# Decoder layer on one core: new orders at the joins between stages, and layer norms made by ACT on a sum of opposite sign

### What does this kernel compute?

```python
# x: (4, 256, 512), ctx: (4, 64, 512)
x = layernorm(x + self_attention(x))       # 32 heads of 16, rope, causal mask, out_w, out_b
x = layernorm(x + cross_attention(x, ctx)) # 32 heads of 128, 8 key/value heads, rms norm of q and k
x = layernorm(x + ffn(x))                  # base_w, base_b, and the two best of 8 low-rank experts
# layernorm(x) = (x - mean) / sqrt(var + 1e-5), no weights
```

### Which lines change?

It has five parts.

1. First norm. The low part of the output weights (`wos`) is made in four pieces in turns 26 to 29 of self-attention and no longer in one piece behind it. The first output products run between the last turns of self-attention, into other PSUM banks. ACT makes the normalized tile in two operations, `mean - ro` and then times `rstd`; DVE made it in one, and ACT copied it to `yacc`. The tile now has the opposite sign and goes straight to `yacc`; the factor of the keys (`wqk`) and later sums turn the sign back.
2. First group. Group 0 has its own order; the low parts of its output weights (`wxs`) and of its values (`vsp`) are made by DVE, before by POOL.
3. The other groups keep their order; the cut between two rounds of the loop lies two queries later.
4. Last group. Its values, outputs and turns stand in another order, and POOL's `base_low` and `wx_low` stand between its steps of the softmax.
5. Second and third norm. ACT makes both in two operations. Before, DVE made the second in one, and of the third POOL made the first six tiles and DVE the last two.

```diff
 # POOL
+                if i in WO_TURNS:                       # range(26, 30)
+                    k = i - WO_TURNS[0]
+                    pool.wait_ge(wo_hi, 1)
+                    minus(wos[:, 0, k], wos[:, 1, k], woraw[:, k]).then_inc(wo_lo, 1)
...
-            pool.wait_ge(wo_hi, 1)
-            minus(wos[:, 0], wos[:, 1], woraw[:]).then_inc(wo_lo, 1)
...
+            for t in range(NT):
+                rstd1(t)
+                if t + 2 < NT:
+                    biased_residual(t + 2)
+                if t in (3, 4):
+                    wq_low(t - 1, t - 1)
...
+            def first_attend():
+                wq_low(4, 0)
+                for j in range(3):
+                    query_rms(j)
+                    add_mask(j, j)
+                    less_max(j, j)
+                    if j < 2:
+                        wq_low(5 + j, 1 + j)
+                    over_sum(j, j)
+                query_rms(3)
+                add_mask(3, 3)
+                less_max(3, 3)
+                over_sum(3, 3)
+                wq_low(7, 3)
...
-                nc.gpsimd.tensor_tensor(yacc[:, t], x2c[:, t % 2], basebs[:], ALU.add).then_inc(f_bias, 1)
+                nc.gpsimd.tensor_tensor(yacc[:, t], basebs[:], x2c[:, t % 2], ALU.subtract).then_inc(f_bias, 1)
...
-                if t < POOL_FINALS:
-                    pool.wait_ge(h_rstd, t + 1)
-                    nc.gpsimd.tensor_scalar(fout[:, t], fo[:, t % 4], small[:, 208 + 2 * (t % 4):209 + 2 * (t % 4)],
-                                            rstd, ALU.subtract, ALU.mult).then_inc(h_out, 1)
 # ACT
+            def centred(dst, src, mean):
+                return nc.scalar.activation(dst, src, ACT.Identity, bias=mean, scale=-1.0)
+            def scaled(dst, src, factor):
+                return nc.scalar.activation(dst, src, ACT.Copy, scale=factor)
...
+            def norm1(t):
+                s = t % 2
+                act.wait_ge(o_stat, 2 * t + 2)
+                centred(x1d[:, s], ro[:, s], small[:, 140 + 2 * s:141 + 2 * s]).then_inc(o_cent, 1)
+                act.wait_ge(o_cent, t + 1)
+                act.wait_ge(o_rstd, t + 1)
+                scaled(yacc[:, t], x1d[:, s], col(RSTD1, t)).then_inc(x1_done, 1)
...
+            norm1(1)
+            a_copies(4)
+            a_copies(5)
+            a_parts(4)
+            x1_parts(0)
+            norm1(2)
+            a_copies(6)
+            x1_parts(1)
+            a_parts(5)
+            norm1(3)
...
+            def norm2(t):
+                s = t % 2
+                act.wait_ge(f_stat, 2 * t + 2)
+                centred(x2d[:, s], yacc[:, t], small[:, 156 + 2 * s:157 + 2 * s]).then_inc(f_cent, 1)
+                act.wait_ge(f_cent, t + 1)
+                act.wait_ge(f_rstd, t + 1)
+                if t >= 2:
+                    act.wait_ge(f_bias, t - 1)
+                scaled(x2c[:, s], x2d[:, s], col(RSTD2, t)).then_inc(f_x2, 1)
...
+            for t in range(NT):
+                mean = 208 + 2 * (t % 4)
+                act.wait_ge(h_stat, 2 * t + 2)
+                centred(fout[:, t], fo[:, t % 4], small[:, mean:mean + 1]).then_inc(h_cent, 1)
+                act.wait_ge(h_cent, t + 1)
+                act.wait_ge(h_rstd, t + 1)
+                scaled(fout[:, t], fout[:, t], small[:, 220 + t % 4:221 + t % 4]).then_inc(h_out, 1)
 # DVE
-            def layer1b(t, s):
-                dve.wait_ge(o_rstd, t + 1)
-                dve.wait_ge(y_init, t + 1)
-                nc.vector.tensor_scalar(x1c[:, s], ro[:, s], small[:, 140 + 2 * s:141 + 2 * s],
-                                        small[:, 64 + s:65 + s], ALU.subtract, ALU.mult).then_inc(x1_done, 1)
...
+            def first_wx_low(j):
+                dve.wait_ge(wx_hi, j + 1)
+                tt(wxs[:, j, 1], wxraw[:, j], wxs[:, j, 0].bitcast(F32), ALU.subtract).then_inc(wx_lo, 1)
+            def first_z_low():
+                dve.wait_ge(z_hi, 1)
+                tt(vsp[:, 1], VTx[:, 0], vsp[:, 0].bitcast(F32), ALU.subtract).then_inc(z_lo, 1)
 # PE
+            turn_max(NI - 1)
+            turned(NI - 2, 0)
+            values(NI - 3)
+            turn_att(0)
+            turned(NI - 2, 1)
+            turn_out(NI - 3)
+            turn_att(1)
+            turned(NI - 1, 0)
+            values(NI - 2)
+            pe.wait_ge(wo_lo, KC)
+            out_product(0)
+            turned(NI - 1, 1)
+            turn_out(NI - 2)
+            out_product(1)
+            turn_att(2)
             values(NI - 1)
+            turn_att(3)
...
-            pe.wait_ge(wo_lo, 1)
-            pe.wait_ge(s_exp, 4 * NI)
-            out_product(0, 0)
-            turn_out(NI - 1)
-            with pe.Fori(1, NT // 2) as u:
-                turn_att(2 * u, 0)
-                out_product(2 * u - 1, 1)
-                turn_x1(2 * u - 2, 0)
-                turn_att(2 * u + 1, 1)
-                out_product(2 * u, 0)
-                turn_x1(2 * u - 1, 1)
...
+            for t in range(4, NT):
+                out_product(t)
+                turn_x1(t - 2)
+                if t + 2 < NT:
+                    turn_att(t + 2)
...
+                values_out(g, 3)
+                values_out(g, 4)
+                turn_probs(g, 0, 0)
+                values_out(g, 5)
+                turn_probs(g, 1, 1)
+                values_out(g, 6)
+                values_out(g, 7)
+                turn_probs(g, 2, 0)
+                turn_probs(g, 3, 1)
```

More of the change, by code:

```diff
@@ L241, in decoder_layer, with col @@
         LOW_BANK = 3
-        POOL_FINALS = 6
+        def col(first, t):
+            return small[:, first + t:first + t + 1]
+        RSTD1, RSTD2, VAR2, VAR1 = 224, 232, 240, 248
         def y_bank(c):
@@ L473, in wq_low, with biased_residual, rstd1 @@
                 minus(wqs[:, j, 0], wqs[:, j, 1], wqraw[:, j]).then_inc(wq_lo, 1)
-            pool.wait_ge(wo_hi, 1)
-            minus(wos[:, 0], wos[:, 1], woraw[:]).then_inc(wo_lo, 1)
+            def biased_residual(t):
+                pool.wait_ge(d_xres[t % 2], 16 * (t // 2) + 16)
+                nc.gpsimd.tensor_tensor(xres[:, t % 2], xres[:, t % 2], outbs[:], ALU.add).then_inc(o_res, 1)
+            def rstd1(t):
+                pool.wait_ge(o_ve, t + 1)
+                nc.gpsimd.tensor_tensor(col(RSTD1, t), col(VAR1, t), mhalf[:, 0:1], ALU.pow).then_inc(o_rstd, 1)
+            pool.wait_ge(d_bias, 16)
+            biased_residual(0)
+            biased_residual(1)
             wq_low(0, 0)
             wq_low(1, 1)
[L480 to L487, removed]
+            for t in range(NT):
[4 more added lines that the diff above has]
+                    wq_low(t - 1, t - 1)
             def prob_of(j):
@@ L572, in last_attend @@
                 wx_low(h + 1, 1)
+                query_rms(h + 2)
+                add_mask(h + 2, 2)
+                wx_low(h + 2, 2)
+                less_max(h + 2, 2)
+                wx_low(h + 3, 3)
                 over_sum(h + 2, 2)
                 query_rms(h + 3)
-                wx_low(h + 2, 2)
+                base_low(0)
                 add_mask(h + 3, 3)
-                wx_low(h + 3, 3)
+                base_low(1)
                 less_max(h + 3, 3)
-                base_low(0)
+                base_low(2)
                 over_sum(h + 3, 3)
[L581 to L587, removed]
+                base_low(3)
+            def first_attend():
[12 more added lines that the diff above has]
+                wq_low(7, 3)
+            first_attend()
+            attend(1)
+            with pool.Fori(2, XG - 1) as g:
                 finish(g - 1)
@@ L722, in _ @@
             qk_copy(NT - 2, 1)
-            for k in range(1, NI + 2):
-                if k <= NI:
-                    shift_out(k - 1)
+            for k in range(1, NI):
+                shift_out(k - 1)
                 if k >= 2:
@@ L732, in _ @@
                     qk_copy(NT - 1, k - LAST_TURNS[0])
-                if k >= NI:
-                    if k == NI:
+                if k in (28, 29):
+                    if k == 28:
                         act.wait_ge(d_stk[3], NSTK)
[L736 to L758, removed]
+                    a_copies(k - 28)
+            shift_out(NI - 1)
+            exps(NI - 2, 0)
+            exps(NI - 2, 1)
+            a_parts(0)
+            exps(NI - 2, 2)
+            exps(NI - 2, 3)
+            a_parts(1)
+            a_copies(2)
+            for u in range(4):
+                exps(NI - 1, u)
+            a_copies(3)
+            a_parts(2)
+            act.wait_ge(pv, NI)
+            norm1(0)
+            a_parts(3)
+            norm1(1)
[8 more added lines that the diff above has]
+            norm1(3)
+            a_copies(7)
+            x1_parts(2)
+            a_parts(6)
+            norm1(4)
+            x1_parts(3)
+            a_parts(7)
+            norm1(5)
+            x1_parts(4)
+            norm1(6)
+            x1_parts(5)
+            norm1(7)
+            x1_parts(6)
+            x1_parts(7)
             def q_parts(g, j, nh):
```

(266 more changed lines are left out.)

369 lines of the change are left out of this document (115 added, 254 removed).

### What does the profiler show before the change?

How to read it: one execution, slowest core, us unless ns; L and a number is a source line. 1 busy time by engine, 2 the same in 40 slices (tenths; PEclk the granted TensorE clock), 3 DMA queues, 4 the chain that set the end, 5 groups by cost and what they waited for, 6 DMA issues and landing times.

```text
span 786.0 us, 12822 instructions
## 1 busy us (share of the span) xinstructions
PE 740.2 (94%) x4504; PEld 534.2 (68%) x4504; DVE 508.4 (65%) x845; ACT 396.1 (50%) x751; POOL 371.0 (47%) x347
## 2 busy tenths in 40 slices
PE   5899999999999788979999999999999999988995
PEld 4788875555555466657777777777777777766873
DVE  4887776877777287236656666566666574668846
ACT  2251126777777534446645576455564665664210
POOL 3632012342100434585574755846657557373708
PEclk9999997999999899999999999999999999997998
DMA  8505990091930013111120110111101002000002
GB/s 326 181 6 101 165 183 2 3 149 23 153 119 32 1 53 95 53 55 41 28 80 13 40 53 27 60 33 40 53 26 53 13 17 90 1 0 1 1 1 107
DMA packets 23154, 48.74 MB, mean 62 GB/s; under 512 B 4622, under 2 KB 5390, under 8 KB 22414
## 3 DMA queue, kind: packets, MB, share of 16 engines
q1 hardware_dynamic: 23114, 48.20, 24.8%
HBM read 33.02 MB, written 2.10 MB: 45 GB/s over the span
## 4 chain that ended last, share of the span: by engine, by line
PE 77%; POOL 9%; DVE 6%; issue 5%; ACT 2%; DMA 1%; POOLq 0%; SPq 0%; DVEq 0%
PE ps L1481 30%; PE ps L1758 11%; PE ps L1485 7%; PE ps L1747 6%; PE ps L1628 4%; PE ps L1705 4%; PE ps L1612 4%; PE ps L1582 3%; PE ps L1615 3%; PE ps L1585 2%; PE ps L1699 2%; POOL fout L616 2%; POOL xres L484 1%; PE ps L1895 1%; POOL small L495 1%
## 5 line engine op out<-in xcount | busy, mean ns | idle before, releaser
L1481 PE MATMUL ps<-x1T,wqs 128*128 128x512 f32 x768 | 191.2, 399 | 1.4 <-DVE x1T L1159 1.4
L1481 PEld LDWEIGHTS ps<-x1T,wqs 128*128 128x128 f32 x768 | 141.8, 190 | 29.7 <-DVE x1T L1159 1.7
L1101 DVE TENSOR_REDUCE small<-ps 128x4 f32<-128x1024 f32 x64 | 78.0, 1223 | 16.5 <-PE ps L1585 15.1
L665 ACT ACTIVATE pt<-ps 128x512 f32<-128x512 f32 x128 | 69.5, 595 | 32.9 <-PE ps L1615 32.1
L764 ACT ACTIVATE sq<-ps 128x512 f32<-128x512 f32 x64 | 38.2, 596 | 94.9 <-PE ps L1481 94.3
L1481 PE MATMUL ps<-ws,xs 128*128 128x512 f32 x288 | 68.8, 398 | 0.8 <-ACT KTx L638 0.8
L495 POOL TENSOR_TENSOR small<-small,mhalf 128x8 f32<-128x8 f32 x32 | 52.5, 1642 | 24.5 <-DVE small L1201 24.5
L1481 PEld LDWEIGHTS ps<-ws,xs 128*128 128x128 f32 x288 | 54.7, 192 | 12.3 <-ACT KTx L638 1.0
L438 POOL COPY vst<-vx 128x128 f32<-128x128 f32 x32 | 9.3, 293 | 111.7 <-PE ps L1628 108.3
L501 POOL TENSOR_TENSOR prob<-prob,maskx 128x512 f32<-128x512 f32 x32 | 41.2, 1286 | 37.8 <-DVE prob L1207 37.8
L1747 PE MATMUL ps<-wxs,vsp 128*128 128x512 f32 x192 | 54.5, 417 | 4.3 <-DVE vwa L1233 4.2
(11 more groups left out here) (178 smaller groups left out, 1448.0 us busy)
## 6 DMA issues: line engine op xcount, KB each, us to landing
stk<-cpt SPq DMA_DIRECT2D x96, 128.0 KB, 6.1
wqraw<-in_wqT SPq DMA_DIRECT2D x32, 256.0 KB, 2.6
wxraw<-in_woT SPq DMA_DIRECT2D x32, 256.0 KB, 2.6
wraw<-in_wqkv SPq DMA_DIRECT2D x3, 1024.0 KB, 11.9
kvraw<-in_wkT SPq DMA_DIRECT2D x2, 1024.0 KB, 6.6
kvraw<-in_wvT SPq DMA_DIRECT2D x2, 1024.0 KB, 10.7
xraw<-in_xT SPq DMA_DIRECT2D x8, 256.0 KB, 6.0
xres<-in_x SPq DMA_DIRECT2D x8, 256.0 KB, 2.7
```

What stands on the lines that cost most here:

```text
L665: nc.scalar.activation(pt[:, i % 2, u // 2, u % 2, :, :], heads(ps[:, 4 + u % 2, :], 2), ACT.Exp, scale=0.25).then_inc(s_exp, 1)
L1101: nc.vector.tensor_reduce(heads(top_of(i, c), 2), ps[:, 2 * c:2 * c + 2, :].rearrange("p r (j k) -> p r j k", j=2), AX.X, ALU.max).then_in ...
L1481: last = mm(dst, left(a, k), right(b, k), start=at_ == 0, stop=at_ == len(n) - 1)
```

### How long did it take before?

| | |
|---|---|
| time, median of 3 runs | 785.07 us (783.05 to 787.83) |
| the profiled execution's own time | 787.79 us |
| its span | 786.0 us |
| mean granted TensorE clock | 0.975 |
| busy: PE / DVE / ACT / POOL | 740.2 / 508.4 / 396.1 / 371.0 us |
| chain that ended last: PE / POOL / DVE / issue / ACT | 77% / 9% / 6% / 5% / 2% |

### What was expected?

PE was taken to bound the kernel with unchanged work, so only joins could win: 13 us first norm, 3 first group, 5 last group, 3 drain, sum 24; 785 - 24 = 761 us, 8 chances in 10 for 751 to 772 us.

### Did it help?

New time over old: 0.9897, so faster.

The kernel takes 777.58 us (median of 7 runs, 776.52 to 777.88) where it took 785.07 us (median of 7 runs beside them, 782.66 to 788.97). The ratio is 0.9897, with a 95% interval of 0.9872 to 0.9923: 1% faster, and outside the range that was given.

A forecast was written before the change was run, and what follows sets the result against it.

The forecast's parts named there:

- four joins: Places where PE waits or runs at a reduced clock: first norm 13 us, first group 3, last group 5, drain 3.
- The term of 13 us: First norm: PE should nearly set the pace, winning three quarters of 17 us of start, latency and reduced clock.
- the rival: First norm: ACT waits for each rstd, eight tiles take 56 us, other gains are lost: about 795 us; slower, chance 0.03.
- The weight split of 4.50 us on POOL: First norm: the start waits behind this split; doing it earlier was a reason for the 13 us.
- The two products inside the end of attention: First norm: two output products run within the end of attention, a reason for the 13 us.
- The last group: From 700 to 720 us PE is busy 13.86 of 20 us; spreading values ahead of the last softmax returns perhaps 5 us.
- The first group: POOL's serial softmax sets the pace and loses weight splits to DVE: 3 us.
- The drain: End of the kernel: PE itself is busy to about 777 us, so faster finals give only 3 us.
- the second norm: Said to be hidden behind PE; no gain counted.

### Why was the prediction wrong?

The prediction was 761 us, 24 us less than before, as the sum of four joins: 13 us at the first norm, 3 us in the first group, 5 us in the last group, 3 us in the drain. Measured were 7.5 us between the medians and 11.0 us between the traces.

**The main cause of the outcome: the kernel gained at the join of self-attention and first norm, and at no other place by more than 1.5 us, while two of the four joins lost.** The two query products behind the norm that PE makes as one (24 matmuls, the joined ones) start at 300.1 us where they started at 311.4 us, with 0.3 us of that from earlier stretches: 11.0 us, as much as the whole traces differ by. For the same 284 matmuls PE idles 6.7 us less, and is busy for 4.3 us less, at a granted clock of 1.00 and no longer 0.94. The term of 13 us was nearly met, and PE sets the pace as was said: the third to the eighth output product stand 3.6 us apart, before 4.0, and PE is busy all of that time. So the rival, ACT holding tiles back to 7 us each, didn't come. But that the size fits is partly luck. The prediction took 17 of 46.5 us for start, latency and clock, having counted only 29.4 us of matmuls; PE was busy for 39.05 of the 46.5 us, with the last turns of self-attention and with matmuls at the lower clock, and idle for 7.45 us. And its reasons were partly wrong:

- *The weight split of 4.50 us on POOL*, named first in the prediction since it stood on the chain of waits, was hardly ever waited for. Made late again in the changed kernel it cost 0.7 us; made early in the old kernel, alone, it gained nothing (784.34 us, ratio 0.9992). The first product waited for the attention rows, which were ready 6 us after the split (271.1 and 264.8 us). The split was a piece of the chain without being the limit of the products.
- *The two products inside the end of attention* are worth 1.3 us: put behind the last values they delay the queries by that, and the kernel takes 778.8 us.
- *The norm's last step off DVE*, which the prediction didn't count among its reasons, is worth 2.65 us at this join: with that step back on DVE the queries start so much later, counted from the first product. That kernel, with the second norm on DVE too, took 780.89 us. Before, DVE was busy for 17.19 of the 20.14 us from the third to the eighth output product.
- The rest, some 6 us, is left for the new order of rows and turns: ACT copies the attention rows of the first tiles between the exponentials, and no turn of a normalized tile stands among the first four products. In PE's waits 2.6 us for the attention rows and 2.8 us for the normalized tile are gone, and the first product takes 3.03 us at full clock instead of 4.92. It takes 3.0 to 3.1 us too in each of the kernels with the split late, the two products behind the last values or the norms on DVE, and 4.91 us in the old kernel with the early split alone; so none of these three pieces alone is what keeps the clock up. This remainder is by subtraction, as if the pieces added up, and it wasn't changed alone. The other PSUM banks of the products and the copy of the tile that ACT no longer makes weren't either.

**The step that failed most: the last group, +5 us predicted, -2.2 us measured.** From 20 us in which PE was busy for 13.86 us the prediction concluded that other work moved there, or ahead of it, would fill the gap. But the gap is the last head's softmax, a serial chain over DVE, POOL and ACT, and its length didn't change: from POOL's power operation to the end of the last multiplication it is 11.6 us before and after. The new order runs values and outputs of the older group ahead of the last head's queries and scores, so the chain starts 3.7 us later (41.3 and not 37.5 us after the first values product of the round) while PE has less left to do beside it. Some 1.5 us come back behind the chain. With the old order of this group alone the stretch was 57.5 us again and not 59.8, and the kernel took 776.64 us.

**The first group: +3 us predicted, -0.6 us measured.** POOL's chain did get shorter, by 2.2 us from the first power operation to the fourth head's mask, since DVE took over the weight splits. But the chain began 2.8 us later, since the scores of the first head are turned behind one more query product. With that step alone put back the start returned to 8.0 us behind the joined products, and yet the stretch shrank by 0.7 us only (776.28 us): then the chain's own 2.2 us were lost again (30.9 us from the first power operation to the fourth head's mask, 28.8 in the changed kernel and 31.0 before), since ACT's exponential stands behind the next query half in its order and was the one to wait. The prediction read only POOL's share of the loop and not what the new orders of PE and ACT put ahead of it.

**The drain: 3 us predicted, 1.5 us measured, and 1.1 us in the second norm**, which the prediction called hidden. Nearly right in its sum. That PE and not POOL's finals set most of the end was right: PE's last product ends at 777.5 us before and 768.1 us after, and what follows it went from 8.5 to 6.9 us. POOL's piece that ends at 781.77 us wasn't the last final, though: DVE made those of the last two tiles, until 783.5 us. In the second norm, putting the last step back on DVE gave back 0.8 of the 1.1 us; the third norm wasn't changed alone.

**The base of the sum.** The rows came from an execution that took 787.79 us at a mean granted clock of 0.975; runs of the same kernel beside the experiments lie between 781.8 us (0.990) and 789.1 us (0.977). Part of that spread lies ahead of everything that acts at the joins. From 120 to 140 us the granted clock was 0.79 in the trace before and 0.83 in the trace after, but 1.00 in the trace of the kernel with the two products behind the last values. There the late values product of self-attention stands at 251.4 us, and at 254.3 and 254.0 us in the other two. The 3.5 us between the traces' 11.0 us and the medians' 7.5 us are of the size of this spread. How many of the timed runs had the lower clock there isn't shown.

### What carries over to other kernels?

Where engines run fixed orders, a stretch in which the busiest engine idles is often the length of a serial chain over the others: ask first when that chain starts, and put its head ahead of the filler, not the filler ahead of it. A piece on the chain of waits is worth what lies between its end and the end of the next best releaser, which may be nothing, so take it away alone before it carries a sum. When work moves from one engine to another, read the new order of every engine that the chain passes through, not only the one that is relieved.

### What did the runs show of the hardware that was not expected?

POOL slows down while DVE makes the splits that it was relieved of. In the first group before, and then after:

```profile
325.07 1.28 POOL L389 TENSOR_TENSOR wqs<-wqraw,wqs 128x512 fp32r<-128x512 f32 x1
326.81 1.04 POOL L511 TENSOR_TENSOR prob<-prob,small 128x512 f32<-128x512 f32 x1 [0.46 <-DVE small L1220]
```

```profile
315.64 1.53 DVE L1343 TENSOR_TENSOR wxs<-wxraw,wxs 128x512 fp32r<-128x512 f32 x1
316.59 1.75 POOL L392 TENSOR_TENSOR wqs<-wqraw,wqs 128x512 fp32r<-128x512 f32 x1
...
318.17 0.72 DVE L1343 TENSOR_TENSOR wxs<-wxraw,wxs 128x512 fp32r<-128x512 f32 x1
318.33 1.46 POOL L525 TENSOR_TENSOR prob<-prob,small 128x512 f32<-128x512 f32 x1
```

The same two operations of POOL take 1.75 and 1.46 us where they took 1.28 and 1.04, and DVE's splits of one size take from 0.64 to 1.53 us in these runs. For the third and fourth head, with no such split of DVE beside it, the second operation takes 1.04 us again. The Trainium skill says in "SBUF — State Buffer", section "Who interferes with whom", that a DVE instruction with two SBUF inputs contends with a GpSimd instruction that reads SBUF; the trace agrees, with these numbers.

ACT's two norm operations take 0.72 us each where its plain copies of a tile of the same size take 0.58 to 0.65. The Trainium skill ("ScalarE: Activation LUTs", section "What ACT_TABLE_LOAD costs") gives about 93 ns for each operand that holds one value per partition; each of the two operations has one, and the trace agrees with about 0.1 us. POOL's one operation for a tile of the third norm took 2.08 us before, ACT's two take 1.44.
